# Plain float32 products in place of split ones, in two dense layers of a graph network

## The edit

The two layers multiply `T` and the weights as they are, in float32. The split copies of W1, W2, X and R are gone, with the instructions that made them; W1 and W2 come in one round of loads. ReLU writes its result once, into two alternating tiles.

```diff
-        W1p, W2p = ([m.sb(f"ne_{w}{part}", [P, k, k2], F32R) for part in ("high", "low")] for w, k, k2 in (("W1", 2, 2 * D), ("W2", 4, D)))
-        with ExitStack() as load:
-            W2 = Mem(nc, load).sb("ne_W2", [P, 4, D])
-            load_all(nc, C, "ne_second", [(W2[:, :, :], A["l3_w2"].rearrange("(h p) d -> p h d", p=P))])
-            split_in_two(nc, Mem(nc, load), "ne_W2", [(W2[:, :, :], W2p[0][:, :, :], W2p[1][:, :, :])])
-        W1 = m.sb("ne_W1", [P, 2, 2 * D])
+        W1, W2 = m.sb("ne_W1", [P, 2, 2 * D]), m.sb("ne_W2", [P, 4, D])
...
-            split_in_two(nc, m, "ne_W1", [(W1[:, :, :], W1p[0][:, :, :], W1p[1][:, :, :])])
...
 @block.tensor
                     def layer1(s, r):
-                        pe.wait_ge(xlow, s + 1)
                         for o in range(4):
                             if not first(s, 1):
                                 pe.wait_ge(relued, s * 4 + (o - 3))
-                            for k, (h, x, y) in enumerate(PART_PRODUCTS):
-                                ins = nc.tensor.matmul(C.bank[o][:, :], W1p[y][:, h, o * P:(o + 1) * P], X[x][:, h, :],
-                                                       start=k == 0, stop=k == len(PART_PRODUCTS) - 1)
+                            for h in range(2):
+                                ins = nc.tensor.matmul(C.bank[o][:, :], W1[:, h, o * P:(o + 1) * P],
+                                                       T[:, bass.ds(s, 1), h, :].rearrange("p o e -> p (o e)"), start=h == 0, stop=h == 1)
                             ins.then_inc(one, 1)
                     def layer2(s, r):
...
                         for o in range(4):
-                            pe.wait_ge(rlow, s * 4 + (o + 1))
+                            pe.wait_ge(relued, s * 4 + (o + 1))
                             for q in range(2):
-                                for k, (x, y) in enumerate(((0, 0), (0, 1), (1, 0))):
-                                    ins = nc.tensor.matmul(C.bank[4 + 2 * r + q][:, :], W2p[y][:, o, q * P:(q + 1) * P], R[x][:, o, :],
-                                                           start=o == 0 and k == 0, stop=o == 3 and k == 2)
-                            ins.then_inc(two, 1)
+                                ins = nc.tensor.matmul(C.bank[4 + 2 * r + q][:, :], W2[:, o, q * P:(q + 1) * P], R[:, r, o, :], start=o == 0, stop=o == 3)
+                        ins.then_inc(two, 1)
...
 @block.scalar
-                    def high_x(s, r):   # X high <- T, ahead of layer 1
...
-                            nc.scalar.activation(R1[:, o % 2, :], C.bank[o][:, :], ACT.Relu, bias=bias1[:, o:o + 1], scale=scale1[:, o:o + 1]).then_inc(relued, 1)
...
-                            nc.scalar.activation(R[0][:, o, :], R1[:, o % 2, :], ACT.Copy).then_inc(rhigh, 1)
+                            nc.scalar.activation(R[:, r, o, :], C.bank[o][:, :], ACT.Relu, bias=bias1[:, o:o + 1], scale=scale1[:, o:o + 1]).then_inc(relued, 1)
...
 @block.vector
-                    def low_x(s, r):    # X low <- T - X high
-                    def low_r(s, r):    # R low <- R1 - R high
...
```

More of the change, by code:

```diff
@@ L2119, in nodes_l3 @@
         m = Mem(nc, ctx)
-        W1p, W2p = ([m.sb(f"ne_{w}{part}", [P, k, k2], F32R) for part in ("high", "low")] for w, k, k2 in (("W1", 2, 2 * D), ("W2", 4, D)))
-        with ExitStack() as load:
-            W2 = Mem(nc, load).sb("ne_W2", [P, 4, D])
-            load_all(nc, C, "ne_second", [(W2[:, :, :], A["l3_w2"].rearrange("(h p) d -> p h d", p=P))])
-            split_in_two(nc, Mem(nc, load), "ne_W2", [(W2[:, :, :], W2p[0][:, :, :], W2p[1][:, :, :])])
-        W1 = m.sb("ne_W1", [P, 2, 2 * D])
+        W1, W2 = m.sb("ne_W1", [P, 2, 2 * D]), m.sb("ne_W2", [P, 4, D])
         g1, b1, g2, b2 = (m.sb(f"ne_{x}", [P, k]) for x, k in (("g1", 4), ("b1", 4), ("g2", 2), ("b2", 2)))
         eps1 = m.sb("ne_eps", [P, 1])
-        load_all(nc, C, "ne", [(W1[:, :, :], A["l3_w1"].rearrange("(h p) d -> p h d", p=P)),
+        load_all(nc, C, "ne", [(W1[:, :, :], A["l3_w1"].rearrange("(h p) d -> p h d", p=P)), (W2[:, :, :], A["l3_w2"].rearrange("(h p) d -> p h d", p=P)),
                                (g1[:, :], A["l3_g1"]), (b1[:, :], A["l3_b1"]), (g2[:, :], A["l3_g2"]), (b2[:, :], A["l3_b2"]),
@@ L2273, in nodes_l3 @@
             m = Mem(nc, inner)
-            R1 = m.sb("nf_R1", [P, 2, KP])
-            R = [m.sb(f"nf_R{part}", [P, 4, KP], F32R) for part in ("high", "low")]
-            X = [m.sb(f"nf_X{part}", [P, 2, KP], F32R) for part in ("high", "low")]
+            R = m.sb("nf_R", [P, 2, 4, KP])
             st = m.sb("nf_st", [P, 2, n, 6])
-            xhigh, xlow, one, relued, rhigh, rlow, two, kept, sampled = (
-                m.sem(f"nf_{x}") for x in ("xhigh", "xlow", "one", "relued", "rhigh", "rlow", "two", "kept", "sampled"))
+            one, relued, two, kept, sampled = (m.sem(f"nf_{x}") for x in ("one", "relued", "two", "kept", "sampled"))
             with nc.Block() as block:
@@ L2306, in _ @@
                 def _(act):
-                    def high_x(s, r):
-                        if not first(s, 1):
-                            act.wait_ge(one, s * 4)
-                        nc.scalar.activation(X[0][:, :, :], T[:, bass.ds(s, 1), :, :].rearrange("p o h e -> p (o h) e"), ACT.Copy).then_inc(xhigh, 1)
                     def relu(s, r):
@@ L2314, in relu @@
                             act.wait_ge(one, s * 4 + (o + 1))
-                            if not (first(s, 1) and o < 2):
-                                act.wait_ge(rlow, s * 4 + (o - 1))
-                            nc.scalar.activation(R1[:, o % 2, :], C.bank[o][:, :], ACT.Relu, bias=bias1[:, o:o + 1], scale=scale1[:, o:o + 1]).then_inc(relued, 1)
-                            act.wait_ge(relued, s * 4 + (o + 1))
-                            if not first(s, 1):
-                                act.wait_ge(two, s * 4 + (o - 3))
-                            nc.scalar.activation(R[0][:, o, :], R1[:, o % 2, :], ACT.Copy).then_inc(rhigh, 1)
-                    run_steps(act, n, [(0, high_x), (1, relu)])
+                            if not first(s, 2) and o == 0:
+                                act.wait_ge(two, s + (-1))
+                            nc.scalar.activation(R[:, r, o, :], C.bank[o][:, :], ACT.Relu, bias=bias1[:, o:o + 1], scale=scale1[:, o:o + 1]).then_inc(relued, 1)
+                    run_steps(act, n, [(0, relu)])
                 @block.vector
                 def _(dve):
-                    def low_x(s, r):
-                        dve.wait_ge(xhigh, s + 1)
-                        nc.vector.tensor_tensor(X[1][:, :, :], T[:, bass.ds(s, 1), :, :].rearrange("p o h e -> p (o h) e"),
-                                                X[0][:, :, :], ALU.subtract).then_inc(xlow, 1)
-                    def low_r(s, r):
-                        for o in range(4):
-                            dve.wait_ge(rhigh, s * 4 + (o + 1))
-                            nc.vector.tensor_tensor(R[1][:, o, :], R1[:, o % 2, :], R[0][:, o, :], ALU.subtract).then_inc(rlow, 1)
                     def keep(s, r):
+                        dve.wait_ge(two, s + 1)
                         for q in range(2):
-                            if q == 0:
-                                dve.wait_ge(two, s * 4 + 4)
                             nc.vector.tensor_copy(T[:, bass.ds(s, 1), q, :].rearrange("p o e -> p (o e)"), C.bank[4 + 2 * r + q][:, :]).then_inc(kept, 1)
@@ L2345, in keep @@
                                                T[:, bass.ds(s, 1), q, 0:w].rearrange("p o e -> p (o e)")).then_inc(sampled, 1)
-                    run_steps(dve, n, [(0, low_x), (1, low_r), (2, keep)])
+                    run_steps(dve, n, [(0, keep)])
             mv, sd, tmp = m.sb("nf_mv", [P, 2, 2]), m.sb("nf_sd", [P, 2]), m.sb("nf_tmp", [P, 2])
```

## What the kernel has to compute

```python
def _batchnorm(x, gamma, beta):
    mu = jnp.mean(x, axis=0)
    var = jnp.var(x, axis=0)
    return gamma * (x - mu) * jax.lax.rsqrt(var + BN_EPS) + beta
...
h = node_new + (1.0 + epsilon) * node_rep          # 18870 x 256
h = jax.nn.relu(_batchnorm(h @ W1, gamma1, beta1)) # W1: 256 x 512
h = jax.nn.relu(_batchnorm(h @ W2, gamma2, beta2)) # W2: 512 x 256
return h                                           # the caller adds x
```

## Where the time went without the edit

| what | us |
|---|---|
| median of 3 runs | 4846.68 |
| profiled execution, its time | 4844.58 |
| profiled execution, its span | 4843.1 |
| TensorE matmul busy over the span | 3662.8 (76%) |
| VectorE busy | 3004.1 (62%) |
| ScalarE busy | 1679.2 (35%) |
| mean granted TensorE clock, share of full | 0.851 |
| start of the `ne_` loads | 3927.00 |
| first product of the `nf_` stage | 4279.52 |
| end of the `nf_` stage's last statistics | 4702.4 |

### Its profile

One profiled execution on the slowest core, in us unless ns is written; L12 is line 12 of the kernel. 1 busy time (PEld: TensorE's weight loads), 2 busy tenths in 40 slices (PEclk: granted clock), 3 DMA queues, 4 the chain that ended last, 5 costly groups with the idle time before them and its releaser, 6 DMA issues. The chain is left out here.

```text
span 4843.1 us, 68519 instructions
## 1 busy us (share of the span) xinstructions
PE 3662.8 (76%) x17046; PEld 2838.1 (59%) x17046; DVE 3004.1 (62%) x9010; ACT 1679.2 (35%) x4054; POOL 2105.5 (43%) x1984
## 2 busy tenths in 40 slices
PE   4563598887787849999699995999622536689985
PEld 1332466665676638888578884777411325568874
DVE  6796586665776647777566664788644435545553
ACT  0121073333776812221111110455444013345553
POOL 0685145554775435554233232777477544400000
PEclk5787599999887979999899998999855669899995
DMA  7101044444664332222211112766355656610019
GB/s 296 46 2 5 17 139 132 128 130 120 193 183 124 96 94 66 66 66 62 69 35 37 35 37 83 235 223 221 104 164 164 214 164 183 182 26 0 0 32 288
DMA packets 425740, 540.46 MB, mean 112 GB/s; under 512 B 72747, under 2 KB 367734, under 8 KB 425468
## 3 DMA queue, kind: packets, MB, share of 16 engines
q1 hardware_dynamic: 346077, 323.17, 20.7%
q0 software_dynamic: 79520, 215.56, 16.6%
HBM read 322.82 MB, written 215.73 MB: 111 GB/s over the span
## 5 line engine op out<-in xcount | busy, mean ns | idle before, releaser
L1722 DVE SCALAR_TENSOR_TENSOR l2e_M<-psum,coef,l2e_M 128x256 f32<-128x256 f32 x1332 | 582.4, 479 | 291.6 <-PE psum L1624 264.7
L1624 PE MATMUL psum<-l2e_Bhigh,l2e_gThigh 128*128 128x512 f32 x1480 | 581.8, 393 | 2.5 <-DVE l2e_M L1722 2.5
L1624 PE MATMUL psum<-l2e_Blow,l2e_gThigh 128*128 128x512 f32 x1480 | 578.5, 391 | 0.0
L1624 PE MATMUL psum<-l2e_Bhigh,l2e_gTlow 128*128 128x512 f32 x1480 | 577.8, 390 | 0.0
L1585 POOL TENSOR_TENSOR l2e_Mlow<-l2e_M,l2e_Mhigh 128x512 fp32r<-128x512 f32 x74 | 95.7, 1293 | 621.3 <-ACT l2e_Mhigh L1673 621.3
L1656 ACT ACTIVATE l2e_gThigh<-psum 128x512 fp32r<-128x512 f32 x74 | 44.3, 599 | 903.2 <-PE psum L1600 903.2
L1048 PE MATMUL psum<-l_W,l_aggT 128*128 128x256 f32 x1184 | 324.8, 397 | 0.0
L1624 PEld LDWEIGHTS psum<-l2e_Bhigh,l2e_gThigh 128*128 128x128 f32 x1480 | 279.4, 189 | 58.9 <-DVE l2e_M L1722 2.9
L1624 PEld LDWEIGHTS psum<-l2e_Bhigh,l2e_gTlow 128*128 128x128 f32 x1480 | 279.0, 189 | 58.7
L1624 PEld LDWEIGHTS psum<-l2e_Blow,l2e_gThigh 128*128 128x128 f32 x1480 | 279.4, 189 | 55.8
L915 POOL DMA_INDIRECT l_G<-sums,sorted_rec x222 | 240.0, 1081 | 142.9 <-PE psum L1035 95.1
(11 more groups left out here) (441 smaller groups left out, 9683.7 us busy)
## 6 DMA issues: line engine op xcount, KB each, us to landing
sums<-R SPq DMA_DIRECT2D x148, 256.0 KB
node_sums<-zero SPq DMA_DIRECT2D x1, 18944.0 KB
dense_sums<-zero SPq DMA_DIRECT2D x1, 18944.0 KB
na_X<-in_x SPq DMA_DIRECT2D x37, 512.0 KB, 5.0
x<-na_X SPq DMA_DIRECT2D x37, 512.0 KB, 3.7
node_sums<-l2e_res SPq DMA_DIRECT2D x74, 256.0 KB, 2.1
nd_X<-x SPq DMA_DIRECT2D x37, 512.0 KB, 3.5
x<-nd_X SPq DMA_DIRECT2D x37, 512.0 KB, 3.2
```

The source lines that it names most:

```text
L1624: ins = nc.tensor.matmul(C.bank[1 + (i + 2 * par) % 4][:, :], gT[x][:, par, 2 * j + h, :], B[y][:, h, 2 * p:2 * p + 2, :].rearrange("p b d ...
L1722: ins = nc.vector.scalar_tensor_tensor(out=out, in0=bank, scalar=c, in1=out, op0=ALU.mult, op1=ALU.add)
```

## Timing with the edit

New time over old: 1.0168, so slower.

The kernel became slower: 4926.52 us (median of 4 runs, 4925.8 to 4929.05) against 4845.73 us in the runs beside it, a ratio of 1.0168 with a 95% interval of 1.0151 to 1.0186. The profiled span went from 4843.1 to 4924.9 us, 81.8 us more.

The account below looks back on a forecast made before the run. The prediction took TensorE to bound the changed stage and summed 94 - 7.5 - 2.3 - 8 = 76 us more, giving 4923 us, with 4905 to 4947 in 8 of 10 cases.

Parts of the forecast that it names:

- TensorE is the limit, so its records set the time: Dense layers: TensorE busy 100 of 100 us at full clock, so time is the number of products times their pace.
- The price of a plain product: Dense layers: two records of 0.43 us, so 0.86 us against 0.70 for the three split products replaced.
- The stage: 94 us more by pace: Dense layers, 37 steps: each goes from 11.2 to 13.7 us, 94 us more in all.
- 7.5 us less by the wait for X's low part: Dense layers: TensorE's 7.5 us of waiting for the low part of X is taken off.
- The first split's 2.3 us: Ahead of the first product: the first split, 1.2 us, and the copy before it go, 2.3 us together.
- The head: 8 us less by one round of loads: Weight loads and splits at the head: of 14.4 us about 6 remain, so 8 us less.
- ScalarE and VectorE's halved work pays nothing: Dense layers: both engines lose about half their work, but were not the limit, so no gain in time.
- The address taken from the loop's register: Products whose tile address comes from the loop's register: could cost 0.02 us a record, 12 to 24 us more.
- The strongest way to the other side: Dense layers: records take 0.23 us in a long row, stage loses some 138 us, kernel near 4690; chance of faster 0.03.
- the main term: Dense layers: the 94 us more over 37 steps from the plain products' price.

## Looking back

### Why the prediction was right

The kernel got slower because one plain float32 product costs TensorE more than the three fp32r products that it replaces, and TensorE was the limit of that stage before and after. A plain product of 512 columns ran as two records of 0.4286 us, 0.857 us in all; three split products took 3 x 0.2333 = 0.700 us. Over 592 products of the two layers the stage from the first product to the aggregation of the statistics went from 423.5 to 513.5 us. With the same 16 products in a step kept in fp32r, a change of the type alone that leaves the low parts out, the whole kernel took 4556.6 us and the stage 142.6: that shows the cause.

The Trainium skill, page "FP8 and Floating Point Precision", section "TensorE Precision Notes", states that true FP32 takes four passes through the array, for the products of high and low parts with each other. The trace agrees in time: an estimate from the page's count, with one cycle of 2.4 GHz a column and pass, is 4 x 512 / 2.4 GHz = 0.853 us, and 0.857 was measured. It came as two records; that each holds two of the passes is an inference, which no row shows. By that rule the hand-made split leaves out one of the four products and would gain about a quarter (an estimate), less what its own pace loses; the measured step is from 0.857 to 0.700 us, 18%.

Point by point:

- *TensorE is the limit, so its records set the time.* Held. It was busy 100 us of 100 in both. Taking one of three split products away brought 134 us of the 138 that the count gives, and putting 196 us of ScalarE and VectorE work back into the plain kernel gave 4927.4 us against 4926.5, inside the spread.
- *The price of a plain product, read from four Gram products (eight records, 0.43 us apart, at a granted clock of 1.00).* Held; this step decided the sign. The loads in the middle of the stage are 0.43 us apart.
- *The stage: 94 us more by pace.* Held: from first product to aggregation 90.0 us more, of which the pace is 93 (1184 x 0.4286 = 507.5 us against 1776 x 0.2333 = 414.3, where a step of 48 split products takes 11.20 us).
- *7.5 us less by the wait for X's low part.* This term was mis-sized. Only 2.4 us of that wait lay inside the stage, ahead of the second step. The other 5.1 us were idle time ahead of the very first product, in which the first norm was worked out and the first split made, and the split's part of it was taken off once more as a term of its own; the rest stayed, as TensorE idles 2.8 us there in the kernel after too. With 2.4 in its place the sum is 94 - 2.4 - 2.3 - 8 = 81 us, and the span grew by 81.8. That it comes so near is in part luck: the stage grew by 90.0 us and not by 91.6, and the 2.3 us of the next point were hidden by the clock.
- *The first split's 2.3 us.* Gone, as forecast: TensorE's idle time ahead of the first product fell from 5.1 to 2.8 us. But the time from the Gram copy to the first product fell by 0.2 us only. In the profiled run after, the granted clock was 0.55 from 4262 to 4265 us, within the Gram products: their eight records took 5.4 us in place of 3.7, and the last 16 one-column records of that stretch 3.1 in place of 2.6, together the 2.2 us. That is the clock in that run, not the change: in the plain kernel with layer 1 in halves, whose code up to there is the same, the clock stayed at 1.00, the eight records took 3.7 us and the stretch 10.96 us, 3.0 less than before.
- *The head: 8 us less by one round of loads.* 14.4 to 6.5 us, 7.9 less.
- *ScalarE and VectorE's halved work pays nothing.* Held, by the run with the 196 us of work put back.
- *The address taken from the loop's register might cost 0.02 us a record.* It cost nothing that shows: the records are 0.43 us apart in both layers, one with a fixed and one with a looped address.
- *The strongest way to the other side, a pace that falls to 0.23 us in a long row.* Ruled out by the trace, where the 0.43 us hold through the whole stage. Cutting layer 1's products into halves of 256 columns gave twice the records at half the distance and 4929.7 us: a record's time is that of its columns.

The sum said 76 us more, and the median lies 79.8 us above the 4846.68 that it started from. The direction, the cause and the main term were right; the miss is the wait ahead of the first product, of which one part was counted twice and the rest never went away. A wait in the table of groups has a total but no place: the timeline tells whether it lies in the stretch that is being summed.

Both kernels start the stage at a granted clock of 0.50, for 3.6 us before (eight records, most of them 0.43 us apart) and for 5.1 us after (the first eight weight loads in the mean 0.73 apart); it costs them 1.7 and 2.1 us, and so next to nothing in the difference.

### What to carry to other kernels

Where TensorE bounds a stage, price a change of operand type by what one product of each type costs, not by calls: three fp32r products of high and low parts (0.70 us for 512 columns) beat one plain float32 product (0.86 us), though the source looks three times as long. Look for the same type elsewhere in the trace, compare the number of records with the number of calls, and take the distance of two starts at a known clock, never the duration of one. And work saved on engines with 40% of slack bought nothing here, and buys something only once the limiting one has come down: with two of three split products ScalarE was at 83% and had just begun to be felt.

### What the runs showed of the hardware that was not expected

An fp32r product of 512 columns costs 0.2333 us with the split tiles and 0.230 us in the kernel of single fp32r products, 8 to 9% above 512 / 2.4 GHz = 0.2133 us, while the plain one, at 0.4286 to 0.4291 us a record, is within 0.6% of two cycles a column. In fp32r the weight load fills 0.19 of the 0.23 us, and in plain halves of 256 columns 0.19 of 0.216. What takes the 0.02 us was not tried.

The Trainium skill, page "TensorE: Matmul & The Clock Gate", section "Back-to-back issue gap", gives N / 2.4 + 2.5 ns for an isolated product at full clock, which for 512 columns is about 216 ns, and measured about 131 ns a product in a sustained stream of weight loads and products. The fp32r streams here stay at 230 to 233 ns, above both, so for this type the measurements stand against the second figure, and are 7 to 8% above the first.

The same four Gram products, unchanged code after hundreds of microseconds of the same stage, ran at full clock in three of the six profiled runs (before, the single fp32r products and the halves of layer 1: eight records in 3.7 us) and partly at half clock in the other three (after, two of three split products and the work put back: 5.4 us). Up to there the plain kernel, the one with the work put back and the one with halves are the same code, and they are found on both sides. A single short stretch can thus differ by 2 us between two runs of the same code, and it takes the trace to see that such a difference is not the change's.
